# Windowed top-k attention: VectorE keeps only the top-k, the engines' loops are put in a new order

### Which function is being tuned?

```
h = layernorm(x) * (1 + ca) + sa
q = relu(h @ enc_q); v = relu(h @ enc_v)          # per head
dist = sqrt(((k_windows - q) ** 2 * metric).sum(-1) + 1e-8)   # 64 keys, masked
topd, loc = top_k(dist, 32)                        # nearest 32
infl = exp(-topd); infl = infl / (infl.sum(-1) + 1e-8)
context = einsum("btk,btkd->btd", infl, v[top_idx])
q_norm = norm(q); gate = q_norm > 0.2
context = context + gate * 0.1 * (q / max(q_norm, 1e-12)) @ heb_mat
x = x + ga * (q * context) @ decoder
x = x + gb * feed_forward(layernorm(x) * (1 + cb) + sb)
```

### What was edited?

VectorE loses four instructions per pair: the statistics of LN2 (`bn_stats`, `bn_aggr`), the context product `CN = pC * RD` and the gate `G0`. LN2's sum comes from ScalarE's copy of X1 (`accum_out`), its variance from a ScalarE Square with `accum_out`. ScalarE copies pC as it is, and GpSimd multiplies it by a refined reciprocal RR. Gate and norms are made once for two pairs at double width, on ScalarE (Sign, Relu) and GpSimd (two products). The scores are made one group earlier, with keys loaded and A expanded earlier, and the loop bodies are in a new order.

```diff
 # SyncE
-                keys(i + 1, 1 - e)
+                keys(i + 2, e)
...
 # GpSimd
                     g.tensor_tensor(ND[:, 1], two[:, 0:1].to_broadcast([P, P]), ND[:, 0],
                                     ALU.subtract).then_inc(newton_step, 1)
+                    need(pool, newton_step, 5 * k + 2)
+                    g.tensor_tensor(RR[:], RD[:], ND[:, 1], ALU.mult).then_inc(newton_step, 1)
...
-                    g.tensor_tensor(CR[:], CN[:], ND[:, 1], ALU.mult).then_inc(newton_step, 1)
+                    g.tensor_tensor(CR[:], CN[:], RR[:], ALU.mult).then_inc(newton_step, 1)
...
             def hebbian(k):
-                    g.tensor_tensor(G[:], G0[:], QH[:], ALU.mult).then_inc(heb_ready, 1)
+                    g.tensor_tensor(QI[:], QH[:], IQ[:], ALU.mult).then_inc(unit_heb, 1)
+                    need(pool, unit_heb, k // 2 + 1)
+                    need(pool, gate_ready, k // 2 + 1)
+                    g.tensor_tensor(G[:], QI[:], open_gate[:], ALU.mult).then_inc(heb_ready, 1)
...
                 weigh(2 * i - 1, 1 - e, 1)
                 distance(2 * i, 0)
-                expand(i + 1, 1 - e, 0)
+                expand(i + 1, 1 - e, 1)
                 refined(i - 1)
+                weigh(2 * i, e, 0)
                 scaled(i - 1)
-                weigh(2 * i, e, 0)
                 distance(2 * i + 1, 1)
                 gated(i - 1, 1 - e)
-                hebbian(i)
-                expand(i + 1, 1 - e, 1)
+                if e == 0:
+                    hebbian(i)
+                expand(i + 2, e, 0)
...
 # ScalarE
             def denominator(k):
-                    need(act, den_summed, k + 1)
+                    need(act, context_ready, k + 1)
+                    need(act, newton_step, 5 * k - 1)
                     a.activation(LD[:], pD, ACT.Ln, bias=eps[:, 1:2]).then_inc(lnden_ready, 1)
+                    a.activation(CN[:], pC, ACT.Copy).then_inc(cn_ready, 1)
...
             def query_norm(k):
                     a.activation(LQ[:], pN, ACT.Ln, bias=eps[:, 2:3]).then_inc(lnq_ready, 1)
+                    a.activation(above[:], pN, ACT.Sign, bias=eps[:, 3:4]).then_inc(above_ready, 1)
                     a.activation(QH[:], pH, ACT.Copy, scale=0.1).then_inc(qh_copied, 1)
+            def query_gate(k):
                     a.activation(IQ[:], LQ[:], ACT.Exp, scale=-0.5).then_inc(invq_ready, 1)
+                    a.activation(open_gate[:], above[:], ACT.Relu).then_inc(gate_ready, 1)
+            def centre(k):
+                    a.activation(minus_mean[:], sum2[:], ACT.Copy, scale=-1.0 / D).then_inc(minus_mean_ready, 1)
+            def spread(k):
+                    a.activation(squared2[:], X1[:], ACT.Square, bias=minus_mean[:],
+                                 accum_out=spread2[:]).then_inc(spread2_ready, 1)
...
-                    a.activation(X1[:], pA, ACT.Copy).then_inc(x1_copied, 1)
+                    a.activation(X1[:], pA, ACT.Copy, accum_out=sum2[:]).then_inc(x1_copied, 1)
...
             def body(i, e):
+                scores(2 * i + 1, 1)
+                centre(i - 2)
+                spread(i - 2)
+                weights_t(i - 1, 1)
+                ln_spread(i - 2)
+                ln_distance(2 * i, 0)
                 rstd(i - 2)
+                distance(2 * i, 0)
                 shift(i - 2)
+                influence(2 * i, 0)
                 normed(i - 2)
-                ln_distance(2 * i, 0)
-                weights_t(i - 1, 1)
-                distance(2 * i, 0)
-                scores(2 * i + 1, 1)
-                influence(2 * i, 0)
-                modulate(i - 2)
                 denominator(i - 1)
-                result(i - 2)
-                query_norm(i)
+                scores(2 * i + 2, 0)
                 if e == 0:
+                    query_norm(i)
                     values(i)
-                scores(2 * i + 2, 0)
+                modulate(i - 2)
+                weights_t(i, 0)
+                if e == 0:
+                    query_gate(i)
                 ln_distance(2 * i + 1, 1)
-                weights_t(i, 0)
+                result(i - 2)
                 distance(2 * i + 1, 1)
+                influence(2 * i + 1, 1)
                 residual(i - 1)
-                influence(2 * i + 1, 1)
...
 # VectorE
             def end_group(n, u):
...
+                    group_ready(n + 1)
                     dve.sem_inc(group_taken)
-                    v.tensor_tensor(CN[:], pC, RD[:], ALU.mult).then_inc(cn_ready, 1)
-                    v.scalar_tensor_tensor(G0[:], pN, 0.04, IQ[:], ALU.is_gt, ALU.mult).then_inc(gate_ready, 1)
-                    v.bn_stats(stats2[:], X1[:]).then_inc(stats2_found, 1)
-                    v.bn_aggr(mv2[:], stats2[:]).then_inc(mv2_ready, 1)
...
 # TensorE
             def body(i, e):
-                scores(i, e, 1)
+                scores(i + 1, 1 - e, 0)
                 weights_t(2 * i - 1, 1 - e, 1)
+                context(i - 1)
                 normed_t(i - 2)
-                context(i - 1)
+                if e == 0:
+                    norms(i)
+                    values(i)
+                scores(i + 1, 1 - e, 1)
                 feed_forward(i - 2)
-                norms(i, e)
-                if e == 0:
-                    values(i)
-                scores(i + 1, 1 - e, 0)
-                attention(i - 1)
                 weights_t(2 * i, e, 0)
+                attention(i - 1)
```

More of the change, by code:

```diff
@@ L119, in build @@
         bb = sb("bb", [P, 2])
-        eps = sb("eps", [P, 3])
+        eps = sb("eps", [P, 4])
         HM2 = sb("HM2", [P, B, NH])
@@ L143, in build @@
         CR = sb("CR", [P, P])
[L144 to L148, removed]
+        RR = sb("RR", [P, P])
+        LQ = sb("LQ", [P, SUPER])
+        IQ = sb("IQ", [P, SUPER])
+        QH = sb("QH", [P, SUPER])
+        above = sb("above", [P, SUPER])
+        open_gate = sb("open_gate", [P, SUPER])
+        QI = sb("QI", [P, SUPER])
+        G = sb("G", [P, SUPER])
         CG = sb("CG", [P, P])
@@ L151, in build @@
         X1 = sb("X1", [P, D])
-        stats2 = sb("stats2", [P, 6])
-        mv2 = sb("mv2", [P, 2])
+        sum2 = sb("sum2", [P, 1])
+        squared2 = sb("squared2", [P, D])
+        spread2 = sb("spread2", [P, 1])
         lnv2 = sb("lnv2", [P, 1])
@@ L166, in build @@
         pC = bank[5][:, 0:P]
-        pD = bank[6][:, 3 * P:4 * P]
-        pN = bank[6][:, 0:P]
-        pH = bank[6][:, P:2 * P]
+        pD = bank[5][:, P:2 * P]
+        pN = bank[6][:, 0:SUPER]
+        pH = bank[6][:, SUPER:2 * SUPER]
         pA = bank[7][:, 0:P]
@@ L227, in build @@
         context_ready = sem("context_ready")
-        stats2_found = sem("stats2_found")
         top8_found = sem("top8_found")
@@ L241, in build @@
         qh_copied = sem("qh_copied")
+        above_ready = sem("above_ready")
         gate_ready = sem("gate_ready")
+        unit_heb = sem("unit_heb")
         heb_ready = sem("heb_ready")
@@ L247, in build @@
         x1_copied = sem("x1_copied")
-        mv2_ready = sem("mv2_ready")
+        spread2_ready = sem("spread2_ready")
         lnv2_ready = sem("lnv2_ready")
@@ L323, in body @@
             def body(i, e):
-                if isinstance(i, int) and i == 1:
+                if isinstance(i, int) and i == 0:
                     sp.wait_ge(key_norms_ready, 2)
-                keys(i + 1, 1 - e)
+                keys(i + 2, e)
                 store(i - 2)
@@ L335, in _ @@
             keys(0, 0)
+            keys(1, 1)
             run(sp, body)
@@ L391, in refined @@
                     g.tensor_tensor(ND[:, 0], DEN[:], RD[:], ALU.mult).then_inc(newton_step, 1)
-                    need(pool, newton_step, 4 * k + 1)
+                    need(pool, newton_step, 5 * k + 1)
                     g.tensor_tensor(ND[:, 1], two[:, 0:1].to_broadcast([P, P]), ND[:, 0],
                                     ALU.subtract).then_inc(newton_step, 1)
+                    need(pool, newton_step, 5 * k + 2)
+                    g.tensor_tensor(RR[:], RD[:], ND[:, 1], ALU.mult).then_inc(newton_step, 1)
             def scaled(k):
                 if known(k, PAIRS):
-                    need(pool, newton_step, 4 * k + 2)
+                    need(pool, newton_step, 5 * k + 3)
                     need(pool, cn_ready, k + 1)
-                    g.tensor_tensor(CR[:], CN[:], ND[:, 1], ALU.mult).then_inc(newton_step, 1)
+                    g.tensor_tensor(CR[:], CN[:], RR[:], ALU.mult).then_inc(newton_step, 1)
             def gated(k, e):
                 if known(k, PAIRS):
[L406 to L409, removed]
+                    need(pool, newton_step, 5 * k + 4)
+                    need(pool, heb_ready, (k - e) // 2 + 1)
+                    by_run = G[:].rearrange("p (r e t) -> p r e t", e=2, t=RUN)
+                    g.tensor_tensor(CG[:].rearrange("p (r t) -> p r t", r=RUNS), CR[:].rearrange("p (r t) -> p r t", r=RUNS),
```

(83 more changed lines are left out.)

### What does the profiler show before the change?

One profiled execution on the slowest core, in us unless ns is written; L12 is line 12 of the kernel. 1 busy time (PEld: TensorE's weight loads), 2 busy tenths in 40 slices (PEclk: granted clock), 3 DMA queues, 4 the chain that ended last, 5 costly groups with the idle time before them and its releaser, 6 DMA issues.

```text
span 438.6 us, 19531 instructions
## 1 busy us (share of the span) xinstructions
PE 319.3 (73%) x6138; PEld 219.8 (50%) x6138; DVE 396.3 (90%) x3340; ACT 278.6 (64%) x857; POOL 248.4 (57%) x405
## 2 busy tenths in 40 slices
PE   3847858787777777786868777778768687877744
PEld 3524536454545545464646454555546454545533
DVE  4998899999999999999999999999999999999960
ACT  2674556676666666666666667666667676666652
POOL 2245456656555666656656555666556656555542
PEclk9988699989898989899898989898999989898976
DMA  8210101101011111111110101111111101011000
GB/s 265 66 43 34 46 32 55 38 22 43 29 45 36 51 36 51 36 51 36 51 36 6 51 30 51 36 51 36 51 36 51 36 30 42 21 45 37 8 7 13
DMA packets 20947, 19.07 MB, mean 43 GB/s; under 512 B 1984, under 2 KB 20544, under 8 KB 20928
## 3 DMA queue, kind: packets, MB, share of 16 engines
q1 hardware_dynamic: 20352, 17.31, 11.7%
q10 hardware_dynamic: 576, 1.52, 1.0%
HBM read 3.62 MB, written 2.10 MB: 13 GB/s over the span
## 4 chain that ended last, share of the span: by engine, by line
issue 37%; POOL 27%; PE 12%; DVE 8%; ACT 8%; POOLq 4%; DMA 2%; SPq 0%; DVEq 0%; ACTq 0%
POOL A L365 7%; POOL Y L373 5%; POOL W L385 5%; PE bank L990 4%; PE bank L1030 3%; POOL O L411 3%; POOL ND L391 3%; POOL CG L408 3%; ACT Y L536 3%; DVE R L799 2%; DMA X<-x 2%; POOLq L265 2%; ACT Y L542 1%; POOLq L411 1%; POOLq L365 1%
## 5 line engine op out<-in xcount | busy, mean ns | idle before, releaser
L799 DVE MATCH_REPLACE8 R<-top,R 128x67 f32<-128x67 f32 x768 | 154.6, 214 | 0.0
L794 DVE MAX8 top<-R 128x8 f32<-128x67 f32 x768 | 117.1, 215 | 0.0
L365 POOL TENSOR_TENSOR A<-Q,HM 128x512 f32 (+1 forms) x64 | 68.5, 1071 | 3.6 <-DVE HM L697 3.6
L385 POOL TENSOR_TENSOR W<-Y,R 128x268 f32<-128x268 f32 x64 | 48.4, 756 | 37.8 <-ACT Y L542 33.8
L391 POOL TENSOR_TENSOR ND<-DEN,RD 128x128 f32<-128x128 f32 x32 | 14.6, 456 | 93.2 <-ACT DEN L570 93.2
L560 ACT ACTIVATE WT<-bank 128x512 f32<-128x512 f32 x64 | 37.8, 591 | 46.3 <-PE bank L990 46.2
L945 PE MATMUL bank<-KN,CO 128*32 128x268 f32 x512 | 49.5, 463 | 22.1 <-POOL A L365 17.2
L799 DVE MATCH_VALUE_LOAD R<-top,R 128x8 f32 x768 | 61.0, 79 | 0.0
L990 PE MATMUL bank<-CO,W 128*128 128x128 f32 x256 | 46.9, 314 | 9.3 <-POOL W L385 9.2
L799 DVE MATCH_REPLACE8 R<-first,S 128x67 f32<-128x67 f32 x256 | 51.5, 214 | 0.0
L951 PE MATMUL bank<-KQ,A 128*32 128x67 f32 x2048 | 50.7, 250 | 0.0
(11 more groups left out here) (123 smaller groups left out, 704.7 us busy)
## 6 DMA issues: line engine op xcount, KB each, us to landing
KQ<-Q SPq DMA_DIRECT2D x32, 160.0 KB, 2.1
KN<-QM SPq DMA_DIRECT2D x32, 160.0 KB, 2.1
HV<-HT SPq DMA_DIRECT2D x16, 160.0 KB, 2.1
X<-x SPq DMA_DIRECT2D x8, 256.0 KB, 7.8
out<-OUT SPq DMA_DIRECT2D x32, 64.0 KB, 1.5
CO<-consts ACTq DMA_DIRECT2D x1, 537.5 KB, 6.8
WE<-weights ACTq DMA_DIRECT2D x1, 449.0 KB, 4.6
WE<-weights ACTq DMA_DIRECT2D x1, 433.5 KB, 7.7
```

Source lines behind the costliest of these rows:

```text
L365: g.tensor_tensor(A[:, u].rearrange("p s k (h t) -> p (s k) h t", t=ROWS), q, m.to_broadcast([P, RUNS, NH, ROWS]), ALU.mult).then_inc(expa ...
L385: g.tensor_tensor(frame, Y[:, u], R[:, u], ALU.mult).then_inc(weights_ready, 1)
L794: v.max(found[:, k], src[:, u, k]).then_inc(top8_found, 1)
L799: v.match_replace(R[:, u, k], found[:, k], src[:, u, k], TAKEN).then_inc(marked, 1)
```

### How fast was the old version?

| what | value |
|---|---|
| time, median of 3 runs (lowest to highest) | 440.17 us (439.16 to 441.05) |
| profiled execution, its own time | 440.42 us |
| its span | 438.6 us |
| busy: PE, PE weight loads | 319.3 us (73%), 219.8 us (50%) |
| busy: VectorE (DVE), ScalarE (ACT), GpSimd (POOL) | 396.3 us (90%), 278.6 us (64%), 248.4 us (57%) |

### What was expected?

The prediction took VectorE to bound the kernel: about 1.1 us saved per pair over 31 to 32 pairs is 34 us, so 440 - 34 + 2 (longer drain) = 408, shaded to 410 us, 8 in 10 between 402 and 426.

### Faster or slower?

The kernel now needs 10.5% more time.

| | before | after |
|---|---|---|
| time, median | 440.61 us (4 runs, 439.16 to 441.81) | 486.42 us (4 runs, 486.06 to 487.44) |
| ratio, 95% interval | | 1.1045 [1.1006, 1.1084] |
| profiled execution, its span | 440.42 us, 438.6 us | 486.06 us, 484.2 us |
| granted TensorE clock, whole span | 0.912 | 0.804 |

The account below looks back on a forecast made before the run.

Parts of the forecast that it names:

- In the steady stretch VectorE sets the pace: Steady stretch before the change: VectorE busy 317.26 of 334 us over 28 pairs, so a pair takes 11.93 us.
- The saving on VectorE: VectorE, per pair: at most 1.60 us, about 1.1 us after deductions, leaving some 10.85 us.
- The 0.25 us taken off for each group end: VectorE, two group ends per pair: the drain partly hidden by the removed instructions and wait remains, 0.25 us each.
- the 1.03 us for the four instructions: VectorE, per pair: statistics 0.294, context product 0.288, gate 0.281 and aggregate 0.165 us leave it.
- the wait for ScalarE's copy of X1: VectorE, per pair: the statistics' wait for this copy goes with them, 0.57 us.
- the round through GpSimd, TensorE and ScalarE: Weighting, transposing, summing, normalising and next weighting, each engine in program order: close to 10.6 us, some gain may become waits.
- The strongest way to the other side: That the lengthened round through GpSimd, PE and ScalarE takes 12.1 us on average, ending near 447 us; slower given 0.05.
- Its other two reasons: In the lengthened round: context awaited before the denominator, and the third GpSimd refinement; no separate sizes, 12.1 us with the gate.
- The work moves onto engines with room: ScalarE and GpSimd: one to one and a half microseconds more per pair each, near 9 us, below 10.85.

### Why was the prediction wrong?

The main cause of the 46 us: with VectorE relieved, the pace passed to a ring of waits through TensorE, ScalarE and GpSimd (each step waits for an earlier one or stands behind it in its engine's program order), into which the change itself had put the double-width gate of every second pair, and whose waits let TensorE's clock fall. VectorE, busy 295 of 370 us, waited 68 us there for GpSimd's weighting. With only the four gate instructions moved to places where their engines wait anyway, the changed kernel went from 486.4 to about 444 us. With only idle products (ten per pair, results unused) in TensorE's waits, which raise its granted clock from 0.82 to 0.99, it went to 454.6. With both it took 430.1 us, 2.2% less than the kernel before.

The two gains, 42 and 32 us, overlap: together they are 56. With the clock kept up by the idle products, moving the gate is worth 24.5 us (454.6 to 430.1), so the other 18 of its 42 are had only where nothing else keeps the clock up. That they come through the clock fits the clock of the whole span, which rose from 0.80 or 0.81 to between 0.88 and 0.90 in the runs that give the 444 us.

Point by point:

- "In the steady stretch VectorE sets the pace" held for the kernel before. With eight idle products per pair on TensorE, and a clock of 1.00 instead of 0.93 in the steady stretch, it took 438.4 us against 439.2: TensorE's clock did not matter there.
- The saving on VectorE was real but mis-sized: 1.1 us per pair were forecast, down to 10.85. Where nothing else holds it up, a group takes 5.59 us, 11.2 per pair; against 11.95 before that is 0.75 us. The 0.25 us taken off for each group end was right (0.26 measured). What was too large is the 1.03 us for the four instructions, the sum of their lengths: VectorE's busy time fell from 22.70 (11.07 + 11.63) to 21.29 us (8.08 + 13.21) per two pairs, only 0.70 per pair, so about a third of these instructions had overlapped with their neighbours. With the wait for ScalarE's copy of X1, which went too, 0.70 + 0.57 - 0.52 for two group ends is 0.75. With this term alone the kernel would still have become faster: 440 - 32 x 0.75 = 416 us.
- The step that failed is the round through GpSimd, TensorE and ScalarE, counted "close to 10.6 us" and so below VectorE's pace; the prediction gives no rows for that count. At full clock, kept up by idle products, the pairs of the changed kernel took 13.4 us when even and 11.1 when odd, 12.24 on average. The count left out how even pairs nest the orders of three engines: on TensorE the norms, the values and the second scores stand ahead of the transposes, on ScalarE those transposes ahead of the gate, on GpSimd the gate's products ahead of the next A, from which the scores are made, and W, the weights for which VectorE waits. With the gate moved as well, the pairs took 11.6 us, still more than VectorE's own 11.2.
- The strongest way to the other side that the prediction named was such a round of 12.1 us, with the gate as one of three reasons; it had this mechanism and nearly this size and was given one chance in twenty. It ended near 447 us, not 486, because it had no clock in it; with the clock kept up by idle products the changed kernel took 454.6 us. Its other two reasons, the context awaited before the denominator and the third refinement on GpSimd, were not undone by themselves.
- The clock had no term at all. TensorE was off the path before, so its clock could be left out; once it is in the ring, half-speed stretches lengthen the pair (an even one took 13.50 us at 1.00 and 15.27 at 0.72). With TensorE kept busy by idle products the kernel lost 32 us with the gate in the ring, and 14 (444 to 430.1) with the gate moved. The Trainium skill, page "TensorE: Matmul & The Clock Gate", section "A second HAM failure mode: psum-queue depth-cycling", describes, for a kernel that cycles through PSUM banks, short idle times between groups of matmuls that make the clock swing between its two levels. The trace agrees on the swing and on the short waits: the longest single wait of TensorE in the steady stretch, the last number of this line, is 2.0 us.

```profile
PE bank L1035 <- ACT OUT L649: 45.0, 27, 2.0
```

- "The work moves onto engines with room" was true and said nothing. Per pair (2662 VectorE instructions in 370 us, 96 per pair, are 27.7 pairs) ScalarE was busy 8.4 us and GpSimd 7.9, less than the 9 us that were estimated. With only the gate steps moved, each engine had the same load and the kernel took 42 us less.
- The order of the loops, the first explanation after the result, is not the cause by itself. The moved work in the order of the kernel before took 493.3 us, worse than with the new order; the old work in the new order took 462.8 us. What exactly lengthens the pairs in these two kernels stays open.

One part of the change was in no experiment alone: VectorE now waits for the next group to be ready before it signals that a group is taken, a signal for which GpSimd's weighting waits. The kernel of 430.1 us still has this, so it did not keep that kernel from being faster than before, but what it costs is not known.

### What carries over to other kernels?

Before taking work off the busiest engine, write down the ring that would set the pace next: every step from one pass to the next in the program order of each engine, for the longest kind of pass, and not busy time per engine, which was 63% and 60% on the two receiving engines and told nothing. What the ring doesn't need in this pass belongs behind its last step, where an engine waits anyway; here four instructions moved that way were worth 42 us, 24.5 of them with the clock kept up. And when TensorE comes into the ring, its clock comes into the sum: look whether the passes of the trace differ with the granted clock.

### What did the runs show of the hardware?

Ten products per pair whose results nobody uses made the kernel 32 us faster (486.4 to 454.6 us), through the granted clock. The clock moves within a single pair. These are windows of 1 us of the changed kernel, around a fall to the lower of its two levels (0.50, 1.2 GHz) and the rise back to 2.4 GHz:

```profile
225.00:226.00 1.00, 0.48 (x4) 0.38 (x4) 0.29 (x3) 0.00 (x0) 1.00 (x3) 1.00 0.00 0
226.00:227.00 1.00, 0.28 (x3) 0.04 (x1) 1.00 (x11) 0.69 (x2) 0.99 (x2) 1.00 0.00 0
227.00:228.00 1.00, 0.38 (x3) 0.39 (x4) 1.00 (x10) 0.97 (x4) 0.71 (x2) 1.00 0.00 0
228.00:229.00 1.00, 0.47 (x7) 0.29 (x10) 1.00 (x11) 0.72 (x4) 1.00 (x2) 1.00 0.23 66
229.00:230.00 1.00, 1.00 (x17) 0.33 (x21) 1.00 (x10) 0.89 (x4) 1.00 (x2) 0.76 0.00 0
230.00:231.00 1.00, 1.00 (x33) 0.82 (x30) 1.00 (x10) 0.00 (x0) 1.00 (x2) 0.50 0.00 0
...
232.00:233.00 1.00, 0.32 (x8) 0.30 (x12) 1.00 (x10) 0.96 (x3) 0.00 (x0) 0.50 0.00 0
233.00:234.00 1.00, 1.00 (x51) 0.95 (x47) 1.00 (x11) 1.00 (x5) 0.00 (x0) 0.50 0.00 0
234.00:235.00 1.00, 1.00 (x50) 0.71 (x39) 1.00 (x11) 0.80 (x3) 0.00 (x0) 0.50 0.00 0
235.00:236.00 1.00, 1.00 (x4) 0.82 (x4) 1.00 (x10) 1.00 (x5) 0.17 (x1) 0.50 0.00 0
236.00:237.00 1.00, 1.00 (x7) 0.91 (x6) 0.62 (x7) 0.25 (x2) 0.84 (x3) 0.83 0.00 0
237.00:238.00 1.00, 1.00 (x14) 0.61 (x13) 0.00 (x0) 1.00 (x4) 1.00 (x3) 1.00 0.00 0
```

Before the fall, from 225 to 229, TensorE was busy 0.28 to 0.48 of each microsecond, with gaps of at most 1.34 us; before the rise it was busy without a break from 232.68 on. The same transposes (L996) took 1.12 us at the lower level (at 230.88) and 0.66 at full clock (at 225.62). The Trainium skill, page "TensorE: Matmul & The Clock Gate", section "Part 1: The HAM clock gate", says that the throttled clock is the default and that activity releases it. The traces agree: with the idle products the clock of the steady stretch was 0.99 to 1.00, in all three kernels that had them.

On ScalarE each sum taken along with an activation (`accum_out`) shows as a second instruction, ACTIVATION_READ_ACCUMULATOR, of 186 ns behind the Square and 194 ns behind the copy of X1, on average in the changed kernel.
